# Rows and activations of the routed experts transposed by DMA, and four PSUM banks for the down output

### What does this kernel compute?

```python
# x: (2, 8192, 2048) f32; 8 experts, top 2
x = x + block1(layernorm(x))   # in-projection to 2 x 4096, causal conv of 4 taps,
                               # silu(conv) * D * silu(gate), out-projection
y = layernorm(x)
probs = softmax(y @ w_gate)                       # w_gate: 2048 x 8
topk_w, topk_ids = top_k(probs, 2); topk_w /= sum(topk_w)
combine = sum(topk_w[..., None] * one_hot(topk_ids, 8), axis=1)
gu  = einsum('th,ehf->etf', y, w_gate_up)         # per expert 2048 -> 2 x 1024
act = silu(gate half) * up half
eo  = einsum('eti,eih->eth', act, w_down)         # 1024 -> 2048
routed = einsum('te,eth->th', combine, eo)
shared = (silu(y @ sh_gate) * (y @ sh_up)) @ w_sh_down   # 2048 -> 2 x 4096 -> 2048
x = x + routed + shared
```

### What does the change do?

Gathered rows go into one buffer `xg`, and a DMA from SyncE transposes them into one of two buffers `xgT`. The activation `act` is transposed by a DMA from SyncE into `actT`. TensorE's transposes in the routed stage and the copies out of PSUM behind them are gone, and the down groups write four PSUM banks, `p[4]`, `p[5]` and the two that the transposes held.

```diff
...
         act = at("act", [128, IM], BF16, RY + 8 * KB)
         actT = at("actT", [128, IM], BF16, RY + 10 * KB)
 
-        xg = [at("xg%d" % i, [128, D], BF16, RY + (16 - 4 * i) * KB) for i in range(2)]
-
+        xg = at("xg", [128, D], BF16, RY + 16 * KB)
+        xgT = [at("xgT%d" % i, [128, D], BF16, RY + (20 - 8 * i) * KB) for i in range(2)]
         ysl = at("ysl", [128, D], F32, R1)
-        xgT = at("xgT", [128, D], BF16, RY + 20 * KB)
 
         rt = [0]
 
...
 
         p = [ctx.enter_context(nc.psum_tensor("p%d" % i, [128, 512], F32)) for i in range(6)]
         pb = [ctx.enter_context(nc.psum_tensor("pb%d" % i, [128, 1024], BF16)) for i in range(2)]
+        py = [p[4][:], p[5][:], pb[0][:].bitcast(F32), pb[1][:].bitcast(F32)]
 
 
         g_c = sem("pool_consts")
...
         s_o = [sem("out_stored%d" % i) for i in range(4)]
 
         s_cv = sem("expert_weights_converted")
-        s_xg = [sem("token_rows_in%d" % i) for i in range(2)]
+        s_xg = sem("token_rows_in")
+        s_xt = [sem("token_rows_transposed%d" % i) for i in range(2)]
         s_wp = [[sem("expert_piece%d_%d" % (s, i)) for i in range(NPC)] for s in range(2)]
         p_g = sem("pe_expert_gate_up")
         a_rs = sem("act_expert_silu")
         v_ra = sem("dve_expert_act")
+        s_at = sem("expert_act_transposed")
         p_y = sem("pe_expert_down")
         v_y = sem("dve_y_out")
         a_y = sem("act_y_out")
...
         PB0_H = 0
         PB0_B = NT + 1
         PB1_B = NT
-        PB0_R = PB0_B + NT
-        PB1_R = PB1_B + NT
-
-        def pb0_tx(j):
-            return PB0_R + (0 if j == 0 else 1 if j == 1 else 2 * j - 1)
-
-        def pb0_ta(j):
-            return PB0_R + (2 + 2 * j if j < NB - 1 else 2 * NB - 1)
 
 
         STATS = {0: [4, 5], 1: [6, 7], 2: [8, 9], 3: [10], 4: [11], 5: [12], 6: [13], 7: [14], 8: [15]}
...
                 up_item(i)
 
 
-            def tx(j):
-                n0, n1 = pb0_tx(j), PB1_R + j
-                t.wait_ge(s_xg[j % 2], 16 * (j // 2 + 1))
-                t.wait_ge(v_t0, n0)
-                for i in range(8):
-                    ins = t.transpose(pb[0][:, i * 128:(i + 1) * 128],
-                                      xg[j % 2][:, i * 128:(i + 1) * 128], ident[:])
-                ins.then_inc(p_t0, 1)
-                t.wait_ge(a_t1, n1)
-                for i in range(8):
-                    ins = t.transpose(pb[1][:, i * 128:(i + 1) * 128],
-                                      xg[j % 2][:, (8 + i) * 128:(9 + i) * 128], ident[:])
-                ins.then_inc(p_t1, 1)
-
             for q in range(2):
                 w = wd0 if q == 0 else wd1
                 if q == 0:
...
                     n = q * 8 + tt // 2
                     if tt % 2 == 0:
                         t.wait_ge(s_ac[n % 2], 16 * (n // 2 + 1))
-                    if q == 1 and tt == NT - 1:
-                        tx(0)
                     for cc in range(2):
                         idx = (q * NT + tt) * 2 + cc
                         if idx < 4:
...
             def gate_up(j):
                 s = pos[j][0]
                 w = gua if s == 0 else gub
-                t.wait_ge(v_t0, pb0_tx(j) + 1)
-                t.wait_ge(a_t1, PB1_R + j + 1)
+                t.wait_ge(s_xt[j % 2], 16 * (j // 2 + 1))
                 for g in range(4):
                     uses[s][g] += 1
                     t.wait_ge(s_wp[s][g], 16 * uses[s][g])
...
                     else:
                         t.wait_ge(v_ra, 2 * (j - 1) + g // 2 + 1)
                     for k in range(KD):
-                        ins = t.matmul(p[g][:], xgT[:, k * 128:(k + 1) * 128],
+                        ins = t.matmul(p[g][:], xgT[j % 2][:, k * 128:(k + 1) * 128],
                                        w[:, g * 8192 + k * 512:g * 8192 + (k + 1) * 512],
                                        start=k == 0, stop=k == KD - 1)
                     ins.then_inc(p_g, 1)
...
             def down(j):
                 s = pos[j][0]
                 w = dna if s == 0 else dnb
-                t.wait_ge(v_t0, pb0_ta(j) + 1)
+                t.wait_ge(s_at, 16 * (j + 1))
                 for c in range(4):
                     if c % 2 == 0:
                         uses[s][4 + c // 2] += 1
                         t.wait_ge(s_wp[s][4 + c // 2], 16 * uses[s][4 + c // 2])
-                    n = 4 * j + c
-                    if n < 2:
+                    if j == 0 and c == 0:
                         t.wait_ge(v_tb, 1)
-                    elif c % 2 == 0:
-                        t.wait_ge(v_y, n // 2)
-                    else:
-                        t.wait_ge(a_y, n // 2)
+                    if j and c % 2 == 0:
+                        t.wait_ge(v_y, 2 * (j - 1) + c // 2 + 1)
+                    elif j:
+                        t.wait_ge(a_y, 2 * (j - 1) + c // 2 + 1)
                     for k in range(8):
-                        ins = t.matmul(p[4 + c % 2][:], actT[:, k * 128:(k + 1) * 128],
+                        ins = t.matmul(py[c], actT[:, k * 128:(k + 1) * 128],
                                        w[:, c * 4096 + k * 512:c * 4096 + (k + 1) * 512],
                                        start=k == 0, stop=k == 7)
                     ins.then_inc(p_y, 1)
 
-            def ta(j):
-                t.wait_ge(v_ra, 2 * (j + 1))
-                t.wait_ge(v_t0, pb0_ta(j))
-                for i in range(8):
-                    ins = t.transpose(pb[0][:, i * 128:(i + 1) * 128],
-                                      act[:, i * 128:(i + 1) * 128], ident[:])
-                ins.then_inc(p_t0, 1)
-
             for j in range(NB):
                 gate_up(j)
-                if j + 1 < NB:
-                    tx(j + 1)
                 if j:
                     down(j - 1)
-                ta(j)
             down(NB - 1)
 
 
...
                 for tt in range(NT):
                     u = q * NT + tt
                     row = xrd[u % 4]
-                    if u == 2 * NT - 1:
-                        out0(pb0_tx(0), xgT[:, 0:1024], pb[0][:])
                     v.wait_ge(s_xd[u % 4], 16 * (u // 4 + 1))
                     for cc in range(2):
                         idx = 2 * u + cc
...
                 v.wait_ge(p_g, 4 * j + 2 * g + 2)
                 v.wait_ge(a_rs, 2 * j + g + 1)
                 if j:
-                    v.wait_ge(p_t0, pb0_ta(j - 1) + 1)
+                    v.wait_ge(s_at, 16 * j)
                 v.scalar_tensor_tensor(act[:, g * 512:(g + 1) * 512], sgr[g][:],
                                        meta[:, 2 * L + 1:2 * L + 2].bitcast(F32), p[2 * g + 1][:],
                                        ALU.mult, ALU.mult).then_inc(v_ra, 1)
...
                 dst = ysb if j < NB - 1 else ysl
                 if 0 < j < NB - 1:
                     v.wait_ge(s_y[c // 2], 16 * j)
-                v.tensor_copy(dst[:, c * 512:(c + 1) * 512], p[4][:]).then_inc(v_y, 1)
+                v.tensor_copy(dst[:, c * 512:(c + 1) * 512], py[c]).then_inc(v_y, 1)
 
             v.wait_ge(s_mt, 16)
 
...
             for j in range(NB):
                 expert_act(j, 0)
                 expert_act(j, 1)
-                if j + 1 < NB:
-                    out0(pb0_tx(j + 1), xgT[:, 0:1024], pb[0][:])
                 if j:
                     y_out(j - 1, 0)
                     y_out(j - 1, 2)
-                if j:
-                    v.wait_ge(p_y, 4 * j)
-                out0(pb0_ta(j), actT[:], pb[0][:])
             y_out(NB - 1, 0)
             y_out(NB - 1, 2)
 
...
             a.wait_ge(s_tb, 16 * 2 * NT)
             a.dma_start(meta[:].rearrange("p (l two) -> p l two", two=2),
                         tb_h.rearrange("(l p) two -> p l two", p=128)).then_inc(s_mt, 16)
-            out1(PB1_R, xgT[:, 1024:2048], pb[1][:])
-
 
             for i in range(4):
                 a.wait_ge(s_o[i], 16 * 8)
...
                     if j:
                         a.wait_ge(v_ra, 2 * (j - 1) + g + 1)
                     a.activation(sgr[g][:], p[2 * g][:], AF.Silu).then_inc(a_rs, 1)
-                if j + 1 < NB:
-                    out1(PB1_R + j + 1, xgT[:, 1024:2048], pb[1][:])
                 if j:
                     for c in (1, 3):
                         a.wait_ge(p_y, 4 * (j - 1) + c + 1)
                         if j >= 2:
                             a.wait_ge(s_y[c // 2], 16 * (j - 1))
-                        a.copy(ysb[:, c * 512:(c + 1) * 512], p[5][:]).then_inc(a_y, 1)
+                        a.copy(ysb[:, c * 512:(c + 1) * 512], py[c]).then_inc(a_y, 1)
             for c in (1, 3):
                 a.wait_ge(p_y, 4 * (NB - 1) + c + 1)
-                a.copy(ysl[:, c * 512:(c + 1) * 512], p[5][:]).then_inc(a_y, 1)
+                a.copy(ysl[:, c * 512:(c + 1) * 512], py[c]).then_inc(a_y, 1)
 
 
         @block.gpsimd
...
             def rows(j):
                 L = pos[j][1]
                 g.indirect_dma_start(
-                    xg[j % 2][:], None, x2_h,
```

(29 more changed lines are left out.)

### Where does the old version spend its time?

How to read it: one execution, slowest core, us unless ns; L and a number is a source line. 1 busy time by engine, 2 the same in 40 slices (tenths; PEclk the granted TensorE clock), 3 DMA queues, 4 the chain that set the end, 5 groups by cost and what they waited for, 6 DMA issues and landing times.

```text
span 3658.9 us, 47524 instructions; the slowest of 8 cores (3636.2 to 3658.9 us)
## 1 busy us (share of the span) xinstructions
PE 3585.0 (98%) x18266; PEld 1676.0 (46%) x18266; DVE 977.6 (27%) x1800; ACT 554.7 (15%) x774; POOL 604.4 (17%) x769
## 2 busy tenths in 40 slices
PE   5999999999999999999999999999999999999998
PEld 3444444444444444444444444444444444444444
DVE  6755555555300332110100011001101111111111
ACT  4422222222100121000000000000001111111111
POOL 3200000000000111001011000000003434444443
PEclk9999999999999999999999999999999999999999
DMA  8299777999577786498999999566976595958547
GB/s 241 47 135 134 107 111 107 137 139 141 145 189 191 232 241 79 77 124 109 114 111 116 139 146 148 152 187 198 225 206 195 129 277 132 253 115 275 140 82 189
DMA packets 175587, 568.63 MB, mean 155 GB/s; under 512 B 47747, under 2 KB 80643, under 8 KB 162307
## 3 DMA queue, kind: packets, MB, share of 16 engines
q0 software_dynamic: 100000, 363.52, 59.8%
q1 hardware_dynamic: 63014, 176.77, 16.4%
q10 hardware_dynamic: 12352, 25.31, 1.8%
HBM read 1027.31 MB, written 205.07 MB: 337 GB/s over the span
## 4 chain that ended last, share of the span: by engine, by line
PE 95%; DMA 3%; DVE 1%; issue 1%; POOL 0%; ACT 0%; DVEq 0%; SPq 0%; ACTq 0%; POOLq 0%
PE p L571 14%; PE p L454 12%; PE p L546 12%; PE p L411 12%; PE p L478 12%; PE p L485 12%; PE p L429 12%; PE p L592 7%; DMA out<-ysb,idy 1%; DMA ring<-wi 1%; PE pb L601 0%; PE pb L523 0%; PE pb L518 0%; DMA xra<-x 0%; PE p L421 0%
## 5 line engine op out<-in xcount | busy, mean ns | idle before, releaser
L411 PE MATMUL p<-xT,ring 128*128 128x512 bf16 x2048 | 469.9, 383 | 15.3 <-DMA ring<-wi 12.0
L478 PE MATMUL p<-x2T,ring 128*128 128x512 bf16 x2048 | 468.8, 382 | 3.9 <-issue 3.9
L485 PE MATMUL p<-x2T,ring 128*128 128x512 bf16 x2048 | 463.3, 379 | 1.2 <-DVE ab L765 1.2
L429 PE MATMUL p<-xT,ring 128*128 128x512 bf16 x2048 | 462.8, 379 | 0.0
L454 PE MATMUL p<-wo,hch 128*128 128x512 bf16 x2048 | 444.3, 379 | 0.0
L546 PE MATMUL p<-wd,ach 128*128 128x512 bf16 x2048 | 442.4, 379 | 0.0
L411 PEld LDWEIGHTS p<-xT,ring 128*128 128x128 bf16 x2048 | 201.4, 99 | 260.9 <-issue 26.1
L478 PEld LDWEIGHTS p<-x2T,ring 128*128 128x128 bf16 x2048 | 201.5, 98 | 248.4 <-issue 11.1
L485 PEld LDWEIGHTS p<-x2T,ring 128*128 128x128 bf16 x2048 | 200.4, 98 | 243.8 <-issue 2.8
L546 PEld LDWEIGHTS p<-wd,ach 128*128 128x128 bf16 x2048 | 200.3, 98 | 241.4
L454 PEld LDWEIGHTS p<-wo,hch 128*128 128x128 bf16 x2048 | 199.9, 98 | 238.5
(11 more groups left out here) (145 smaller groups left out, 2156.8 us busy)
## 6 DMA issues: line engine op xcount, KB each, us to landing
xwb<-xw POOLq DMA_DIRECT2D x42, 2048.0 KB, 46.5
ring<-wi POOLq DMA_DIRECT2D x32, 1024.0 KB, 18.6
hch<-hd SPq DMA_DIRECT2D x16, 2048.0 KB, 11.1
ring<-su POOLq DMA_DIRECT2D x32, 1024.0 KB, 23.4
ach<-ad SPq DMA_DIRECT2D x16, 2048.0 KB, 9.7
xrb<-x SPq DMA_DIRECT2D x48, 512.0 KB, 12.5
xra<-x SPq DMA_DIRECT2D x16, 1024.0 KB, 18.4
hd<-hb SPq DMA_DIRECT2D x64, 256.0 KB, 13.9
```

The source lines that it names most:

```text
L411: ins = t.matmul(p[po][:], w[:, k * 128:(k + 1) * 128], xs(xT, k)[:, c * 512:(c + 1) * 512], start=k == 0, stop=k == KD - 1)
L429: ins = t.matmul(p[po + 1][:], w[:, (KD + k) * 128:(KD + k + 1) * 128], xs(xT, k)[:, c * 512:(c + 1) * 512], start=k == 0, stop=k == KD - 1)
L478: ins = t.matmul(p[po][:], w[:, k * 128:(k + 1) * 128], xs(x2T, k)[:, c * 512:(c + 1) * 512], start=k == 0, stop=k == KD - 1)
L485: ins = t.matmul(p[po + 1][:], w[:, (KD + k) * 128:(KD + k + 1) * 128], xs(x2T, k)[:, c * 512:(c + 1) * 512], start=k == 0, stop=k == KD - 1)
```

### How fast was the old version?

| what | value |
|---|---|
| time, median of 3 (lowest to highest) | 3661.81 us (3660.28 to 3663.17) |
| profiled execution, span of its slowest core (core 7) | 3658.9 us |
| spans of the other cores | 3636.2 to 3648.3 us |
| PE busy | 3585.0 us, 98% of the span |
| DVE, ACT, POOL busy | 27%, 15%, 17% |
| chain that ended last | PE 95%, DMA 3% |
| routed stage in the trace of core 7 | from about 2790 us to the end |

### What was expected?

TensorE was taken to bound the routed stage, blocks following without a gap. 3661.8 - 52.7 - 12 + 4 = 3601 us, plus 5 us for short waits, gave 3606 us, range 3588 to 3710.

### What happened to the run time?

Change in run time: +6.0%.

The changed kernel takes 1.0602 times the time of the kernel before (95% interval 1.0558 to 1.0646), about 3882 us beside 3661.8: slower by 6%, where 3606 us was predicted, with a range to 3710. Its span is 3847.8 us, where it had 3658.9 before.

A forecast was written before the change was run, and what follows sets the result against it.

The forecast's parts named there:

- Taking the transposes off TensorE: Routed stage: three groups of eight transposes leave TensorE, 1.35 us a block, 52.7 us over 39 blocks.
- Four PSUM banks for the down output: Down products: the third group starts without the first's copy; of 13.8 us of waits, 12 us counted as gone.
- The last block's transpose: End of the routed stage: the transpose becomes a DMA with full latency in line, an estimated 4 us added.
- 5 us for short waits in bursts of weights: Routed stage, while weights come in: an allowance of 5 us added to the sum of 3601 us.
- 261 GB/s: DMA transposes of each block: at this stated rate 768 KB take about 3 us, leaving the sum as it is.
- The strongest way to a slower kernel: DMA queue: two transposes exceed 22.06 us a block; at 24 us about 3735 us, bursts only between; slower 0.34.

### Why was the prediction wrong?

**The cause.** The kernel became 6% slower because each block now needs two DMA transposes, of 256 KB for the activation and 512 KB for the gathered rows, and these land late whenever an expert's weights come in through the same 16 DMA engines. In the calm, the activation's transpose lands 5.9 us after its issue; in a burst of weights it took 28 to 42 us on core 7, where TensorE stood in 11 places for 224 us together and then ran some 26 us slower at the lower clock. This is shown: with the weights' traffic left out, the changed kernel took 3629 and 3637 us, below the 3643 to 3651 us of the kernel before without that traffic. Why the transposes get so little of the engines is shown only in part. Their packets have 256 bytes and those of the weights 16 KB. With the weights in 4 KB packets instead of 8 KB the same transposes cost 32.6 us of waits and not 183.5, but the pieces were then also issued further apart, 12 us. The Trainium skill, "DMA: Bandwidth & Descriptors", Queues, rings and completion order, says that a DMA engine goes round its queues and drains a whole packet, there a group of typically 9 to 17 descriptors, from one before it takes the next. The trace agrees as far as both kinds of packets went side by side; whether a packet of the records is one of these groups, no run here shows. With the activation alone transposed by DMA 1.4 small packets went for each one of 4 or 16 KB, with the rows alone 2.8.

**Taking the transposes off TensorE saves 1.35 us a block, 52.7 us in all, on the path that sets the end.** Right: calm blocks take 20.72 us, before 22.06.

**Four PSUM banks for the down output, not two, save about 12 us of waits for output copies.** Right in the waits: the 13.8 us are gone, and with two banks and only the rows by DMA such waits came to 7 to 36 us a core. What they are worth in time was not tried by itself; in the profile before, the span of the next slowest core was 10.6 us shorter, so even with all 13.8 us gone from core 7 the gain could not be 12.

**The last block's transpose costs 4 us as a DMA.** Right for the transfer: 5.55 us, 6.0 with what stands around it, where the copy out of PSUM had kept TensorE 1.7 us. The first 16 products behind it then took 6.55 us and not 3.45, which the term left out.

**5 us for short waits in bursts of weights.** This is the term that failed. It measured 224 us, and some 26 more for the lower clock. The windows of the kernel before did show a DMA share of 1.01 in a burst, and showed that 13.8 us of waits for an output copy were already paid there. Behind them stood a transfer that had about a block of time, the adding of the output rows in DRAM: in the routed stage before, VectorE's output copies waited 17.6 us for it (busy us, mean ns, then idle us and releasers):

```profile
L887 DVE COPY ysb<-p 128x512 f32<-128x512 f32 x76 | 52.6, 692 | 167.1 <-PE p L592 149.5 <-DMA out<-ysb,idy 17.6
```

These waits were used for a gain, the banks, and not as the price of putting two more transfers, which had 13.8 and 20.7 us before TensorE would wait for them, into the same stretch.

**By the 261 GB/s that the Trainium skill ("DMA: Bandwidth & Descriptors", Latency and other measured facts) gives for one kernel's DMA transpose, 768 KB take 3 us of a block.** The measurement decides, and differs: in calm blocks the second transpose is issued some 1.7 us after the first and lands 10.0 us later, so the 768 KB take 11.7 us, 67 GB/s. The packets alone, 3072 of 18 ns over 16 engines, would be 3.5 us; what the rest of the 11.7 goes to was not tried, but the engines carry other packets there too, at a share of 0.69. The 3 us were in no term of the sum, but stood beside it as if the time were small. Even 11.7 us fit into a calm block.

**The strongest way to a slower kernel: both transposes together take 24 us and set the pace of every block, 3735 us; with only the bursts affected, the time stays between.** The direction was right, the mechanism wrong. The pace of every block was never at risk; yet the bursts alone cost some 250 us on one core (224 + 26). That is twice what this path gave for all blocks together: 24 us a block are 3.3 above the calm pace of 20.7, 129 us over 39 blocks. The waits came in 11 places, in groups of two or three, with 20 us each at the mean: a few long waits and not many short ones.

Each half of the change loses alone: with only the activations by DMA the kernel took 1.0247 times its time (1.0171 to 1.0324), with only the rows 1.0228 (1.0205 to 1.0251).

### What carries over to other kernels?

Price a DMA on the critical path in the worst stretch of its neighbours, not at the mean share: look up the bursts in the windows, and take the size of the packets on both sides, since here 256-byte packets beside 16 KB ones got little of the engines. Eight transposes on TensorE for 0.45 us are cheap beside a transfer whose latency goes from 6 to 30 us or more in a burst. And a wait of a busy TensorE costs more than its length, as the products behind it run at the lower clock.

### What did the runs show of the hardware that was not expected?

- A DMA transpose from SBUF to SBUF of bf16 moved 256-byte packets, 18 ns each, yet 256 KB took 5.9 us and 768 KB 11.7 us in calm blocks, beside the gathers and adds of rows: 67 GB/s.
- Beside 16 KB packets (614 ns each) the same 256 KB took 25 to 42 us. With the activation alone transposed by DMA, 1.4 small packets went for each one of 4 or 16 KB.
- A plain DMA from GpSimd with runs of 16 KB moved 8 KB packets, and with runs of 2 KB 4 KB packets; with the latter three issues of 2 MB followed each other at 12 us.
- The packets of weights of 8 and 16 KB took 309 and 614 ns, 26.5 and 26.7 bytes per ns and engine. Those of 4 KB took 173 ns by the estimate above, about a tenth fewer bytes per time.
